# A two-layer attention and expert kernel: row fill in spaced pieces, and another order for the second attention's steps

## The chip, the cores and the metric

The kernel runs on one core of a Trainium2 chip, as one program. Five engines work side by side and wait for each other by semaphores: PE (matrix products; its weight loads are shown as PEld), DVE (vector), ACT (activation functions), POOL (GpSimd) and SP (which here only issues DMAs). The metric is the device time of one execution in microseconds (us), lower is better. The median of three runs before was 358.49 us.

## The reference, cut to what matters

Four batches of 256 tokens, 128 features, float32. Each of the two layers is attention and then experts, each behind a layer norm, with a residual.

```python
x = x + _L0_xattn_ref(_layernorm(x), ctx_1024, ctx_1024, mask, ...)      # 16 heads, rotary, masked softmax
x = x + _L0_ffn_ref(_layernorm(x), ...)      # softmax router, top 6 of 40, 32 gated experts of width 64
x = x + _L1_xattn_ref(_layernorm(x), ctx_1024, pad, ...)                 # one head, values are the context itself
x = x + _L1_ffn_ref(_layernorm(x), ...)      # rms norm, nearest of 8 centroids: one gated expert of width 256 a token
...
# _L1_ffn_ref
xn = _rms_norm(x, scale)
ids = jnp.argmin(_dist2(xn, centroids), axis=-1)
for e in range(N_EXPERTS):
    a, g = jnp.split(jnp.einsum('bsd,dh->bsh', xn, up_w[e]), 2, axis=-1)
    y = jnp.einsum('bsh,hd->bsd', a * jax.nn.silu(g), down_w[e])
    out = jnp.where((ids == e)[..., None], y, out)
return out + skip
```

## The kernel before, in words

**Stages.** The first attention runs in 43 slots. Then comes the dense stage: the 32 routed experts are computed for all tokens, two experts of width 64 to a unit, 16 units to a group, and two groups of 512 tokens: 32 units. Then the last layer's experts: each group's 512 tokens are sorted by expert into 11 blocks of 128 rows, and each block is computed with the one expert that it belongs to.

**A unit of the dense stage.** PE forms gate and up (two products in three parts each, high and low halves of the numbers), ACT applies SiLU (L756), DVE multiplies by up (L1113) and by the routing weight that PE has spread over the partitions (L1119), ACT writes the high half (L749), POOL the low half (L598), and PE adds the down product of the unit three back. After unit 16 of a group the sum is evicted (L772) and turned by PE (the step "yT", L1243).

**Weights.** The weights come as 12 pieces of 512 KB through two rooms (`raw`). ACT's `split_weights` waits for a piece, issues the load of the next one on its own DMA queue (L633), and writes the high half (L643); POOL writes the low half (L539). Half of the 24 splits fall in the dense stage, on every second unit, each between two SiLUs.

**The steps of the second attention and the sort.** For each group: yT (add, statistics of the norm; POOL forms the root), norm2 (normalising), k1proj (keys), xT3 (turning), q1 (queries), s1 and s1_ (scores, maximum, exponentials; one batch each), pT and pT_ (turning the probabilities), pv1, oproj1 (output, statistics of the next norm), norm3, skip, xT4 (turning), dist (distances to the centroids), rank (place of each token in the blocks), rows0 to rows3 (four indirect DMAs on POOL that scatter the rows to `row_blocks` in HBM). The table `SECOND` gives the half unit of group 1 at which a step of group 0 is put in; `BESIDE_BLOCKS[0]` gives the half block of group 0 at which a step of group 1 is put in. All four engines read the same tables, and each engine works strictly in its own order: a step that waits holds back all that stands behind it on that engine.

**Rows and blocks.** `row_blocks[g]` has 1408 rows of 264 floats (1056 bytes); rows that no token fills must hold zeros and a token number out of range, so SP first fills all of it (L461) from one row that is repeated. POOL waits for both fills before the first scatter. When a group's rows have landed, SP loads them as blocks (L465, L466); PE turns them (xb0, xb1, xb2), and `block_up`, `hidden_turned` and `block_down` follow, a block's three parts in three successive iterations. The results go out by 22 indirect DMAs on POOL (L611), after all else.

Of the kernel before, what the change touches and what calls it, by code (L numbers as in the profile page):

```python
# [30 lines left out]
P = 128  # L31
# [48 lines left out]
def misc_uses():  # L80
# [6 lines left out]
    for g in range(GROUPS):  # L87
        for at in range(2 * (BLOCKS + 2)):
            uses += [t for t in block_tasks(g, at) if t[0] in MISC_READER]
# [6 lines left out]
    "k1proj": "act", "xT3": "act", "q1": "act", "s1": "act", "s1_": "act", "pT": "act", "pT_": "act", "pv1": "act",  # L96
# [9 lines left out]
SECOND = {"yT": 6, "k1proj": 7, "norm2": 7, "xT3": 9, "q1": 10, "s1": 11, "s1_": 11, "pT": 13, "pT_": 13, "pv1": 14,  # L106
          "oproj1": 16, "norm3": 17, "skip": 18, "xT4": 19, "dist": 21, "rank": 24, "rows0": 27, "rows1": 28, "rows2": 29,
          "rows3": 30}

BESIDE_BLOCKS = ({"yT": 0, "xb0": 0, "norm2": 0, "k1proj": 1, "xT3": 2, "xb1": 3, "q1": 3, "s1": 4, "s1_": 4, "xb2": 5, "pT": 6,  # L110
                  "pT_": 6, "pv1": 7, "oproj1": 8, "norm3": 9, "skip": 10, "xT4": 11, "dist": 12, "rank": 14, "rows0": 15,
                  "rows1": 15, "rows2": 15, "rows3": 15},
                 {"xb0": 0, "xb1": 1, "xb2": 3})
# [23 lines left out]
def unit_tasks(n, late):  # L137
# [4 lines left out]
    return [(name, 0) for name, at in SECOND.items() if at == 2 * u + late]  # L142


def block_tasks(g, at):

    return [(name, g if name.startswith("xb") else 1) for name, when in BESIDE_BLOCKS[g].items() if when == at]

# [12 lines left out]
def build(nc, x, ctx_t, ctx_tok, mask_q, mask_k, pad, small, rows, experts, ident, rope, sel, sort, fill, out):  # L161
    with ExitStack() as ctx:
# [87 lines left out]
        k1T = ropet[:, 0:2, :]  # L250
        halves = [t.rearrange("p (n t) -> p n t", n=2) for t in (early[:, 3584:4608], early[:, 4608:5632])]
        xT3 = [t.rearrange("p (n q) -> p n q", n=2) for t in (early[:, 2560:3072], wT[:, :].bitcast(F32))]
        q1T = [early[:, 3072:3584].rearrange("p (n q) -> p n q", n=2), ropet[:, 2:4, :]]
# [47 lines left out]
        in_sort, filled, rows_out, out_rows = (sem(n) for n in ("in_sort", "filled", "rows_out", "out_rows"))  # L301
# [77 lines left out]
        def _(sp):  # L379
# [80 lines left out]
            for g in range(GROUPS):  # L460
                sp.dma_start(row_blocks[g], fill.to_broadcast([BLOCKS * P, ROW])).then_inc(filled, 16)  # L461
# [7 lines left out]
        def _(pool):  # L469
# [92 lines left out]
            def late_task(name, b):  # L562
# [11 lines left out]
                if name == "rank":  # L574

                    pool.wait_ge(skip_normed, 2 * (b + 1))
# [6 lines left out]
                if name.startswith("rows"):  # L583
                    t = int(name[-1])
                    if t == 0:
                        pool.wait_ge(filled, 16 * GROUPS)
# [17 lines left out]
            for at in range(2 * (BLOCKS + 2)):  # L604
                for name, b in block_tasks(0, at):
                    late_task(name, b)
# [966 lines left out]
```

## Time and profile before

| what | before |
|---|---|
| runs, us | 358.49, 359.38, 353.95 (median 358.49) |
| the profiled execution, us | 355.64 |
| its span, first to last instruction | 353.8 |
| PE busy | 269.3 (76%) |
| DVE, POOL, ACT busy | 206.7, 144.3, 141.9 |
| chain that ended last, by engine | PE 44%, DMA 19%, DVE 18%, POOL 7% |
| mean granted clock of PE | 0.88 of full |

The page is of one execution. Busy PE counts matrix products whose ends are modelled, so a busy PE need not be at its peak. The chain of waits is followed back from the last instruction: at each step to what released it. PE's clock has two levels here, 1.2 and 2.4 GHz; a value between is the mean of a stretch.

### The profile page before, as it was taken

To read this page: it belongs to the slowest core of one execution; us is meant where nothing else is said; L and a number is where in the kernel's file an instruction comes from. 1 tells how busy PE (TensorE), PEld (TensorE's weight loads), DVE (VectorE), ACT (ScalarE), POOL (GpSimd) and SP (SyncE) were. 2 spreads that over 40 slices of the span, in tenths; PEclk is the share of its full clock that TensorE was granted. 3 is DMA by queue.
4 is the path that set the end of the run, shared out by engine and by line. 5 is a ranking of instruction groups with operands and counts; after the bars stand their busy time and mean duration, and the time that the engine had idled before them with its cause. 6 is when DMAs were issued, how large, how long until landed. Compare 5 with 4: busy or idle time off the path is not lost.

```text
span 353.8 us, 4575 instructions
## 1 busy us (share of the span) xinstructions
PE 269.3 (76%) x1460; PEld 173.7 (49%) x1480; DVE 206.7 (58%) x530; ACT 141.9 (40%) x260; POOL 144.3 (41%) x172
## 2 busy tenths in 40 slices
PE   3639888999999897975729968968952967793991
PEld 1423344454454544643517745747631555672781
DVE  4716695576686556863824575365863335583582
ACT  1100044453456676408144544822521563141440
POOL 6364032131214240834447781453671001157674
PEclk9965589999999999998969998996997789678896
DMA  7799917047202204999941100000016000016000
GB/s 215 199 154 198 233 27 206 19 118 122 62 2 62 75 7 52 72 119 76 83 115 51 33 37 0 0 0 2 0 46 187 0 0 0 2 39 212 12 20 10
DMA packets 16151, 25.37 MB, mean 72 GB/s; under 512 B 2080, under 2 KB 12520, under 8 KB 15616
## 3 DMA queue, kind: packets, MB, share of 16 engines
q1 hardware_dynamic: 13312, 17.17, 27.7%
q10 hardware_dynamic: 1728, 6.29, 6.2%
q0 software_dynamic: 1088, 1.61, 1.4%
q8 instruction: 12, 0.20, 0.2%
q14 instruction: 11, 0.09, 0.1%
HBM read 21.30 MB, written 7.59 MB: 82 GB/s over the span
## 4 chain that ended last, share of the span: by engine, by line
PE 44%; DMA 19%; DVE 18%; POOL 7%; issue 5%; ACT 4%; SPq 1%; ACTq 0%; another core or an unknown queue 0%; DVEq 0%; POOLq 0%
PE psum L1175 39%; DMA late<-experts 11%; DVE negmax L1096 3%; DMA big<-qk_scratch 2%; POOL parts L598 2%; DMA row_blocks<-late,place_i 1%; DMA early<-row_blocks 1%; DMA late<-row_blocks 1%; PE psum L1285 1%; PE psum L1458 1%; PE psum L1218 1%; DMA late<-ctx_t 1%; DVE xn L985 1%; DVE stats L814 1%; POOL big L598 1%
## 5 line engine op out<-in xcount | busy, mean ns | idle before, releaser
L1175 PE MATMUL psum<-xs,ws 128*128 128x512 f32 x204 | 62.6, 447 | 0.0
L1096 DVE TENSOR_REDUCE negmax<-psum 128x4 f32<-128x1024 f32 x32 | 39.1, 1222 | 21.7 <-PE psum L1175 21.6
L1175 PEld LDWEIGHTS psum<-xs,ws 128*128 128x128 f32 x204 | 41.0, 206 | 8.5 <-issue 0.5
L719 ACT ACTIVATE early<-psum 128x1024 f32<-128x1024 f32 x32 | 32.7, 1023 | 30.7 <-PE psum L1175 30.6
L1175 PE MATMUL psum<-maskb,id 128*128 128x512 bf16 x115 | 39.5, 419 | 4.8 <-DVE negmax L1096 3.5
L1113 DVE TENSOR_TENSOR early<-early,psum 128x512 f32<-128x512 f32 x32 | 21.9, 684 | 36.0 <-ACT early L756 35.8
L598 POOL TENSOR_TENSOR parts<-early,parts 128x512 fp32r<-128x512 f32 x21 | 26.9, 1283 | 36.5 <-ACT parts L749 36.3
L1175 PE MATMUL psum<-big 32*128 32x256 f32 (+1 forms) x256 | 35.1, 355 | 6.3 <-DMA big<-qk_scratch 6.3
L1175 PEld LDWEIGHTS psum<-big 32*128 32x128 f32 (+1 forms) x256 | 21.0, 203 | 37.3 <-issue 30.0
L1175 PE MATMUL psum<-big,ws 128*128 (+1 forms) x124 | 26.1, 340 | 7.6 <-POOL big L598 6.9
L756 ACT ACTIVATE early<-psum 128x512 f32<-128x512 f32 x32 | 19.1, 597 | 28.1 <-PE psum L1175 28.0
L539 POOL TENSOR_TENSOR ws<-late,ws 128x512 fp32r<-128x512 f32 x12 | 15.2, 1270 | 30.3 <-ACT ws L643 30.3
L1119 DVE TENSOR_TENSOR early<-early,psum 128x512 f32<-128x512 f32 x32 | 22.0, 687 | 8.9 <-PE psum L1175 2.7
L1175 PE MATMUL psum<-parts,ws 128*128 128x512 f32 x66 | 20.6, 425 | 7.0 <-POOL parts L598 6.8
L1175 PEld LDWEIGHTS psum<-big,ws 128*128 128x128 f32 x124 | 18.9, 204 | 10.6 <-ACT parts L749 7.1
L1175 PE MATMUL psum<-big,xs 128*128 x48 | 19.5, 525 | 3.9 <-DVE xs L1034 3.9
L784 ACT ACTIVATE early<-psum 128x256 f32<-128x256 f32 x22 | 8.4, 384 | 25.0 <-PE psum L1175 24.9
L1175 PEld LDWEIGHTS psum<-parts,ws 128*128 128x128 f32 x66 | 12.4, 195 | 11.5 <-ACT big L749 4.8
L1175 PE MATMUL psum<-early,vaug 128*32 128x256 f32 x256 | 17.1, 385 | 0.3
L1141 DVE TENSOR_TENSOR early<-early,psum 128x256 f32<-128x256 f32 x22 | 9.2, 418 | 13.1 <-ACT early L784 9.8
L643 ACT CAST big<-late 128x512 fp32r<-128x512 f32 x12 | 7.4, 616 | 22.1 <-DMA late<-experts 19.1
L539 POOL TENSOR_TENSOR big<-late,big 128x512 fp32r<-128x512 f32 x12 | 15.6, 1298 | 0.0
(233 smaller groups left out, 482.3 us busy)
## 6 DMA issues: line engine op xcount, KB each, us to landing
late<-experts ACTq DMA_DIRECT2D x12, 512.0 KB, 3.8
big<-qk_scratch SPq DMA_DIRECT2D x24, 128.0 KB
row_blocks<-fill SPq DMA_DIRECT2D x2, 1452.0 KB, 35.2
qk_scratch<-parts SPq DMA_DIRECT2D x16, 128.0 KB, 2.8
big<-qk_scratch SPq DMA_DIRECT2D x16, 64.0 KB
early<-sel SPq DMA_DIRECT2D x2, 512.0 KB, 8.1
early<-row_blocks SPq DMA_DIRECT2D x1, 924.0 KB, 7.3
late<-row_blocks SPq DMA_DIRECT2D x1, 924.0 KB, 6.3
```

The source lines that it names most:

```text
L539: nc.gpsimd.tensor_tensor(ws[:, 1, :], src, ws[:, 0, :].bitcast(F32), ALU.subtract).then_inc(wsplit, 1)
L598: nc.gpsimd.tensor_tensor(hs(n)[:, 1, :], h32[:, n % 2, :], hs(n)[:, 0, :].bitcast(F32), ALU.subtract).then_inc(lo_ready, 1)
L643: nc.scalar.copy(ws[:, 0, :], src).then_inc(whi_ready, 1)
L719: nc.scalar.activation(probs[:, t % 4, :, :, :], psum[:, b_bank(t):b_bank(t) + 2, :].rearrange("p r (k q) -> p r k q", k=QT), ACT.Exp).the ...
L756: nc.scalar.activation(sg[:, n % 2, :], psum[:, n % 2, :], ACT.Silu).then_inc(silu_ready, 1)
L784: nc.scalar.activation(sg[:, n % 2, 0:HID], psum[:, n % 2, 0:HID], ACT.Silu).then_inc(blk_silu, 1)
L814: last = nc.vector.bn_stats(stats[:, t // 2, t % 2, :], src(t))
L1096: nc.vector.tensor_reduce(negmax[:, b % 2, :, :].rearrange("p t (r j) -> p r t j", r=2)[:, :, :, j], psum[:, bank:bank + 2, :].rearrange(" ...
L1113: nc.vector.tensor_tensor(sg[:, n % 2, :], sg[:, n % 2, :], psum[:, 2 + n % 2, :], ALU.mult).then_inc(up_read, 1)
L1119: nc.vector.tensor_tensor(h32[:, n % 2, :], sg[:, n % 2, :], psum[:, 4, :], ALU.mult).then_inc(hidden_ready, 1)
L1141: nc.vector.tensor_tensor(h32[:, n % 2, 0:HID], sg[:, n % 2, 0:HID], psum[:, n % 2, HID:2 * HID], ALU.mult).then_inc(blk_hid, 1)
L1175: return nc.tensor.matmul(o, w, r, start=start, stop=stop, skip_group_check=True)
```

## The change

The fill of `row_blocks` is cut into 11 pieces of 128 rows for each group. Each piece is issued by SP when the gates of one more unit are done (group 0's pieces in units 0 to 10, group 1's in units 16 to 26), each group's on its own semaphore. A piece is written as 16 runs of 8 rows, from a source that holds 128 rows.

`SECOND` puts the steps one unit apart, most in the second half of a unit; both groups' key projections move to the dense stage. `BESIDE_BLOCKS` gives each engine its own place for a step: group 1's steps up to oproj1 now stand before block 0 on all engines, the later ones among the first blocks. Group 0's rows are scattered after the last unit, group 1's beside the blocks of group 0. The result scatters of group 0 are issued among the blocks. DVE instead of ACT evicts pT_, ACT normalises for the skip sum in one step ("dist") instead of two, and PE reads the blocks' weight addresses ahead of the last down product, and ahead of group 1's turned blocks.

```diff
-SECOND = {"yT": 6, "k1proj": 7, "norm2": 7, "xT3": 9, "q1": 10, "s1": 11, "s1_": 11, "pT": 13, "pT_": 13, "pv1": 14,
...
+SECOND = {"yT": 7, "norm2": 9, "xT3": 11, "q1": 13, "s1": 15, "s1_": 15, "pT": 17, "pT_": 17, "pv1": 19, "oproj1": 21,
+          "norm3": 23, "skip": 24, "xT4": 25, "dist": 27, "rank": 29}
+KEYS_AT = (5, 6)
...
+                  "oproj1": (0, 0, 0, 0), "norm3": (1, 1, 1, 1), "skip": (2, 2, 2, 2), "xT4": (4, 4, 3, 3),
+                  "xb1": (5, 5, 5, 5), "dist": (6, 6, 6, 6), "rank": (8, 8, 8, 6), "xb2": (11, 11, 11, 11), "rows": (8, 8, 8, 8)},
...
             for g in range(GROUPS):
-                sp.dma_start(row_blocks[g], fill.to_broadcast([BLOCKS * P, ROW])).then_inc(filled, 16)
+                for j in range(BLOCKS):
+                    sp.wait_ge(gates_done, UNITS * g + j + 1)
+                    sp.dma_start(row_blocks[g][P * j:P * (j + 1), :].rearrange("(a r) c -> a (r c)", a=16),
+                                 fill.rearrange("(a r) c -> a (r c)", a=16)).then_inc(filled[g], 16)
...
+            def rows_to_blocks(g):
+
+                pool.wait_ge(filled[g], 16 * BLOCKS)
+                pool.wait_ge(acc4_ready, g + 1)
+                pool.wait_ge(place_ready, g + 1)
+                for t in range(4):
+                    nc.gpsimd.indirect_dma_start(row_blocks[g], bass.IndirectOffsetOnAxis(ap=place_i[:, g, t:t + 1], axis=0),
...
+            rows_to_blocks(0)
             for at in range(2 * (BLOCKS + 2)):
...
+                for name, b in block_tasks(0, "pool", at):
+                    if name == "rows":
+                        rows_to_blocks(1)
+                    else:
+                        late_task(name, b)
+                if at >= 9 and at % 2 == 1 and (at - 9) // 2 < BLOCKS:
+                    block_out(0, (at - 9) // 2)
...
-                elif name in ("pT", "pT_"):
-                    evict(task, pT1[b][int(name == "pT_")], m.rearrange("p (k q) -> p k q", k=QT))
+                elif name == "pT":
+                    evict(task, pT1[b][0], m.rearrange("p (k q) -> p k q", k=QT))
...
+                elif name == "pT_":
+                    nc.vector.tensor_copy(pT1[b][1], m.rearrange("p (k q) -> p k q", k=QT)).then_inc(misc_dve, 1)
...
+            for n in range(N_DENSE - DOWN_LAG, N_DENSE - 1):
+                down(n)
+            weight_at = weights_of(0)
+            down(N_DENSE - 1)
...
-        "sort": sort_tables(), "fill": np.where(np.arange(ROW) == 2 * D, 4.0 * T, 0.0).astype(np.float32)[None]}
+        "sort": sort_tables(), "fill": np.tile(np.where(np.arange(ROW) == 2 * D, 4.0 * T, 0.0).astype(np.float32), (P, 1))}
```

On SP, at the end of its queue, before: the two fills (`row_blocks<-fill`) after the wait for the last exponentials, then the block loads.

```order
L447 DMA big<-maxrow 1x8x256
L458 DMA sortc<-sort 128x316
L461 DMA row_blocks<-fill 1408x264 [waits exps_done]
L461 DMA row_blocks<-fill 1408x264
L465 DMA early<-row_blocks 128x4x264 [waits rows_out]
L466 DMA early<-row_blocks 128x7x264
```

And now:

```order
L452 DMA big<-maxrow 1x8x256
L463 DMA sortc<-sort 128x316
L468 DMA row_blocks<-fill 16x2112 [waits gates_done,exps_done]
L468 DMA row_blocks<-fill 16x2112 [waits gates_done] x21
L473 DMA early<-row_blocks 128x4x264 [waits rows_out]
L474 DMA early<-row_blocks 128x7x264
```

Two DMAs have become 22, each behind a wait for one more unit, and the block loads stand behind all of them.

On PE, from the last down products (`parts,ws`) to the first blocks (`big,xs`, block_up), before; `id,early` after the down products is yT and then xb0, `late,sm` is k1proj, `id,xn` xT3:

```order
L1175 MATMUL psum<-parts,ws 128x512 x6
L1243 MATMUL psum<-id,early 128x128 x4
L1285 MATMUL psum<-id,early 128x128 x4
L1433 TENSOR_LOAD weight_i
L1175 ISA
L1175 MATMUL psum<-big,xs 128x512
L1175 ISA
L1175 MATMUL psum<-big,xs 128x512 x2
L1175 MATMUL psum<-late,sm 128x512
L1247 MATMUL psum<-id,xn 128x128 x4
```

And now, up to pv1 (`ctxn,ctxk` and `ctxnT,ctxk`); oproj1 and the first block follow. L1265 is yT, L1269 xT3, L1308 xb0, L1285 pT and pT_:

```order
L1454 TENSOR_LOAD weight_i
L1197 MATMUL psum<-parts,ws 128x512 x3
L1265 MATMUL psum<-id,early 128x128 x4
L1269 MATMUL psum<-id,xn 128x128 x4
L1197 MATMUL psum<-wT,sm 128x512
L1308 MATMUL psum<-id,early 128x128 x4
L1197 MATMUL psum<-padneg,iddiag 128x512
L1197 MATMUL psum<-ropet,xnT 128x256 x2
...
L1285 MATMUL psum<-id,maskb 128x128 x4
L1285 MATMUL psum<-id,x_in 128x128 x4
L1197 MATMUL psum<-ctxn,ctxk 128x256 x2
L1197 MATMUL psum<-ctxnT,ctxk 128x256 x2
```

All steps from xT3 to oproj1 have moved ahead of the first block; xb0 now stands between the queries and the scores.

On POOL, from the last low parts (L598) on, before:

```order
L581 TENSOR_TENSOR late<-xres,xn 128x4x128
L598 TENSOR_TENSOR parts<-early,parts 128x512
L589 DMA row_blocks<-late,place_i 1408x264
L598 TENSOR_TENSOR xs<-early,xs 128x512
L589 DMA row_blocks<-late,place_i 1408x264 x2
L598 TENSOR_TENSOR parts<-early,parts 128x512
L589 DMA row_blocks<-late,place_i 1408x264
L499 TENSOR_SCALAR veps<-mv 128x4
```

And now:

```order
L589 TENSOR_TENSOR late<-xres,xn 128x4x128
L616 TENSOR_TENSOR parts<-early,parts 128x512
L598 DMA row_blocks<-late,place_i 1408x264 x4
L507 TENSOR_SCALAR veps<-mv 128x4
L508 TENSOR_TENSOR rstd<-veps,half 128x4
```

The four row scatters of group 0 have moved behind the last low part, and the root of group 1's first norm stands right behind them.

## Rows read from the trace of the kernel before

**Rows 1.** Busy time by stretch: from, to, length, each engine (instructions), PE clock, DMA share, GB/s

```profile
137.58:197.59 60.01, 42.66 (x170) 29.77 (x172) 34.62 (x76) 25.15 (x47) 31.75 (x40) 0.91 0.74 82
197.59:266.94 69.35, 54.76 (x234) 39.00 (x236) 40.67 (x95) 31.77 (x60) 37.53 (x35) 0.93 0.05 16
266.94:273.75 6.81, 1.09 (x6) 0.72 (x5) 2.83 (x11) 0.69 (x1) 1.27 (x2) 0.66 0.73 221
273.75:324.50 50.75, 37.83 (x174) 29.37 (x174) 26.79 (x99) 19.41 (x45) 12.30 (x16) 0.80 0.09 29
327.67:346.73 19.06, 18.39 (x106) 15.22 (x106) 14.45 (x45) 8.41 (x24) 12.65 (x14) 0.92 0.06 18
```

**Rows 2.** Chain of waits, 136 to 240 us: start, length, what

```profile
139.67 20.44 DMA late<-experts
...
160.13 20.15 DMA late<-experts
```

**Rows 3.** DMA issues: line, queue, count, size, median us to landing

```profile
late<-experts ACTq DMA_DIRECT2D x12, 512.0 KB, 3.8
...
row_blocks<-fill SPq DMA_DIRECT2D x2, 1452.0 KB, 35.2
```

**Rows 4.** Waits of ACT, 136 to 196 us: for whom, total, times, longest

```profile
ACT big L643 <- DMA late<-experts: 19.1, 2, 9.8
```

**Rows 5.** Waits of PE, 136 to 196 us

```profile
PE psum L1175 <- POOL big L598: 6.9, 2, 6.7
PE psum L1175 <- POOL parts L598: 4.4, 1, 4.4
```

**Rows 6.** Stretches under the fill and under scratch reads (columns of rows 1)

```profile
139.60:150.00 10.40, 8.43 (x38) 6.23 (x40) 9.21 (x28) 5.94 (x11) 7.29 (x12) 1.00 0.94 71
78.00:84.00 6.00, 5.71 (x48) 3.28 (x48) 3.87 (x8) 2.55 (x3) 1.27 (x1) 1.00 0.93 178
```

**Rows 7.** Stretches behind PE's four long waits (columns of rows 1)

```profile
163.12:167.50 4.38, 4.38 (x11) 3.15 (x13) 1.57 (x4) 4.03 (x9) 2.33 (x2) 0.61 1.01 71
183.30:187.50 4.20, 4.20 (x10) 3.02 (x11) 1.96 (x3) 1.13 (x3) 3.84 (x8) 0.53 0.01 3
213.46:217.50 4.04, 4.04 (x13) 2.69 (x13) 2.55 (x4) 1.89 (x4) 0.00 (x0) 0.63 0.00 0
239.97:245.15 5.18, 5.18 (x15) 3.90 (x16) 2.56 (x4) 2.12 (x5) 1.26 (x4) 0.50 0.01 3
```

**Rows 8.** Waits of PE, 197 to 264 us

```profile
PE psum L1279 <- DVE late L1021: 4.7, 1, 4.7
PE psum L1247 <- DVE xn L985: 4.2, 1, 4.2
```

**Rows 9.** Chain of waits, 204 to 215 and 262 to 325 us

```profile
206.90 0.61 DVE x_in L978
...
209.22 1.05 POOL rstd L500
210.30 3.02 DVE xn L985 x4
...
281.71 2.82 PE psum L1175 x10
...
285.66 0.65 ACT x_in L683 x3
...
292.28 2.18 PE psum L1175 x8
...
294.49 0.59 ACT ropet L648
295.22 1.14 PE psum L1175 x8
...
313.06 0.19 DVE place_i L1064
...
324.50 0.66 PE psum L1285 x2
```

More of the change, by code:

```diff
@@ L141, in unit_tasks, with block_tasks @@
         return [task for b in range(B) for task in tail_tasks(SLOTS + u, b)] if late else []
-    return [(name, 0) for name, at in SECOND.items() if at == 2 * u + late]
-def block_tasks(g, at):
-    return [(name, g if name.startswith("xb") else 1) for name, when in BESIDE_BLOCKS[g].items() if when == at]
+    return [("k1proj", b) for b in range(GROUPS) if KEYS_AT[b] == 2 * u + late] + [
+        (name, 0) for name, at in SECOND.items() if at == 2 * u + late]
+def block_tasks(g, engine, at):
+    k = ENGINES.index(engine)
+    return [(name, g if name.startswith("xb") else 1) for name, when in BESIDE_BLOCKS[g].items() if when[k] == at]
 def misc_index(task):
@@ L300, in build @@
         out_done = sem("out_done")
-        in_sort, filled, rows_out, out_rows = (sem(n) for n in ("in_sort", "filled", "rows_out", "out_rows"))
+        in_sort, rows_out, out_rows = (sem(n) for n in ("in_sort", "rows_out", "out_rows"))
+        filled = [sem(f"filled{g}") for g in range(GROUPS)]
         blocks_in = [[sem(f"blocks_in{g}{c}") for c in range(2)] for g in range(GROUPS)]
@@ L685, in misc_task @@
                     last.then_inc(misc_act, 1)
-                elif name in ("pT", "pT_"):
-                    evict(task, pT1[b][int(name == "pT_")], m.rearrange("p (k q) -> p k q", k=QT))
+                elif name == "pT":
+                    evict(task, pT1[b][0], m.rearrange("p (k q) -> p k q", k=QT))
                 elif name == "pv1":
                     evict(task, q1T[b][:, :, :].rearrange("p b q -> p (b q)"), m)
-                elif name in ("dist", "rank"):
+                elif name == "dist":
                     act.wait_ge(shift_ready, b + 1)
-                    a = int(name != "dist")
-                    for t in range(QT):
-                        last = nc.scalar.activation(xn[:, a, t, :], xres[:, a, t, :], ACT.Identity, bias=rms[:, 2, a, t:t + 1],
-                                                    scale=rstd[:, a, t:t + 1])
+                    for t in range(4):
+                        last = nc.scalar.activation(xn[:, t // 2, t % 2, :], xres[:, t // 2, t % 2, :], ACT.Identity,
+                                                    bias=rms[:, 2, t // 2, t % 2:t % 2 + 1], scale=rstd[:, t // 2, t % 2:t % 2 + 1])
                     last.then_inc(skip_normed, 1)
@@ L776, in _ @@
                 for i in range(BLOCKS + 2):
-                    for name, b in block_tasks(g, 2 * i):
+                    for name, b in block_tasks(g, "act", 2 * i):
                         misc_task(name, b)
@@ L1426, in _ @@
                     misc_task(*task)
-            for n in range(N_DENSE - DOWN_LAG, N_DENSE):
-                down(n)
             def weights_of(g):
```

69 lines of the change are left out of this document (31 added, 38 removed).

## The prediction

> **What bounds the kernel now.** I read the views in this order: the chain of waits, the waits behind its longest pieces, then the stretches of the program with the busy time and the granted clock of each, and last the single steps. The kernel has five stretches after the first attention [rows 1]: dense group 0, 60.01 us, in which PE is busy for 42.66; dense group 1 up to the last product and the turned sum, 69.35, PE 54.76; a gap of 6.81 until the first block; the blocks of group 0 with the second attention of group 1 among them, 50.75, PE 37.83; and the blocks of group 1, of which the steady part is 19.06. PE is what is waited for, but in none of the first four is it full. The reader should see there that the clock lies below 1 in each: part of "busy" is time at the lower of its two levels.
>
> In dense group 0 the chain holds two pieces of one kind, 20.44 and 20.15 us, back to back: two loads of expert weights [rows 2]. Twelve such loads land in 3.8 us in the median, and the two fills of the row blocks, of 1452 KB each, land after 35.2 [rows 3]. The fills are issued at the start of this stretch and the two late loads lie just under them. What they stop is ACT: it splits a weight piece between two SiLUs, and waits 19.1 us in two waits for them [rows 4]. SiLU, the gated product, POOL's low part and PE stand behind it in turn: PE's longest waits there, 6.9 and 4.4, are for POOL [rows 5]. While the fill runs, the DMA engines are full (share 0.94) at only 71 GB/s; at another time they move 178 GB/s at 0.93, in reads of the scratch, 16 runs of 8 KB each [rows 6]. The fill is small runs of 1056 bytes, one to a row.
>
> **The change part by part.** All sums are against the profiled execution, 355.64 us, of which the span is 353.8. It stands 2.85 below the median of the three runs, 358.49.
>
> *Fill in pieces.* It removes 2 DMAs of 1408 runs and adds 22 of 16 runs of 8448 bytes, 135 KB each, all on SP's queue; one is let go as a unit's gates are done. A piece takes 135 KB / 178 = 0.8 us of the engines if it goes as the scratch reads do, and 1.9 us if the fill's 71 GB/s hold [rows 6]. I take 0.8, because those reads have the same form. A unit takes 2.7 us (the 43.5 below, through 16), and ACT needs one load of 512 KB per four units: even at 1.9, four pieces and a load need 4 x 1.9 + 3.8 = 11.4 us against 10.9, so on either end the loads are late by less than 1 us. I cost the pieces at nothing; their cover is those four units, and a load that slips past it costs what it slips. SP has only the block loads behind its new waits, which need rows scattered far later. The gain: the two waits for POOL go (11.3), and the slow stretches just after them, 4.38 us at 0.61 and 4.20 at 0.53 [rows 7], give back 0.39 x 4.38 + 0.47 x 4.20 = 3.7. That is 15.0, the low end; the high end is all idle time of the stretch, 60.01 - 42.66, plus 3.7, or 21. What else PE waits for (the first attention's last steps) mostly stays, so I take 16.5, near the low end; the stretch becomes 43.5.
>
> The Trainium skill ("DMA: Bandwidth & Descriptors", section Bandwidth) speaks against cutting the fill: it asks for transfers of 1 MiB and more, and its fixed 2.0 us per DMA plus bytes over 436 GB/s gives an estimate of 5.4 us for a whole fill and 2.3 for a piece, so 11 us become 51 in all. By it the fills before could not have delayed anything by 20 us; the 35.2 us of the trace decide, and the rule would have put this term at no gain, which is the third rival below.
>
> *Steps of the second attention, one per unit.* In dense group 1 the steps stood half a unit apart. PE meets two of them too early: the transposes wait 4.2 us for the first norm and 4.7 for the second [rows 8], and the two stretches after them run at 0.63 and 0.50 of the clock [rows 7], 0.37 x 4.04 + 0.50 x 5.18 = 4.1. With one unit between step and step all that goes, 13.0, which is the high end. Against it: the second key projection comes into this stretch (about 0.5, half of a 1.14 us step [rows 9]); the norm's chain on DVE and POOL takes 3.4 us, from 206.90 to 209.22 + 1.05, and the four normalising instructions up to 3.02 more [rows 9], which is longer than a unit; and the sort ("rank") on DVE moves to the last unit but one, ahead of the final products. I keep 2.5 for these two. So 10.0 are gained, and as low end 3.
>
> *Second attention alone.* Before, block 0 began 6.81 us after the turned sum. Now the whole chain of group 1 lies there. From the chain's rows [rows 9]: statistics and root 3.4; normalising, between 0.61 (one such pass over 128x512) and 3.02, taken at 1.5 since POOL computes little beside it; three small PE steps, each like the output projection, 1.14, so 3.4; four evictions of 0.59, 2.4; both score halves 2.8; maximum and exponentials from 284.53 to 286.31, 1.8; product with the context 2.2; output projection 1.1. That is 18.6. Fourteen handoffs of about 0.07, an estimate from the gaps between those rows, make 19.6. The PE steps in it are 9.5 us at mixed clock; after the idle time PE will run part of them at the lower level, and I add 1.3: 20.9, with ends 18.6 and 28. The cost is 20.9 - 6.81 = 14.1. The scattered rows and their load run under it: the four indirect DMAs stand on POOL before that chain's root, and are out before it is asked for. PE's turned blocks stand between the projection of the queries and the scores; they would cost only if the rows came later than that, and I expect them 3 us sooner.
>
> *Blocks from there.* Stretch four had 37.83 us of PE work. Out of it go the key projection, transposes, query projection, probabilities, scores, context and output projection: 5 x 1.14 + 2.8 + 2.2 + 1.1 = 11.8 [rows 9]; 26.0 remain, at a mean clock of 0.80. Waits that stay: the second norm, some 2 us (4.7 in the other group [rows 8]), and the sort, 1. So 29. The rows of group 1 set the same time: from the place table to the first turned block were 324.50 - 313.25 = 11.3 us [rows 9], and the table is done some 17 us after block 0, 28 together. Ends: 23 (26.0 at full clock, no wait) and 38 (half of the idle time back). Gain 50.75 - 29 = 21.8. The output scatters of group 0, now among these steps on POOL, stand behind the rows of group 1 there and delay nothing.
>
> *Last group.* Its blocks follow at once; the slow clock in its 19.06 us [rows 1] is 0.08 of it, 1.5, and the load of the block weights is ahead of the rows, 0.5: gain 2.0, ends 0 and 3.
>
> **Sum.** 355.64 - 16.5 - 10.0 + 14.1 - 21.8 - 2.0 = 319.4. I forecast **320**.
>
> **Rivals.**
> *The loads stay late in part.* For it: the engines were full, and a piece is still HBM to HBM. If half of ACT's 19.1 us stays, 8 to 9 us come back: 328. Against it: the ten other loads show no such delay, and a piece is an eleventh of a fill.
> *The blocks run cold.* After the wait through the lone attention PE starts the blocks at the lower level and, with the norm's and the sort's waits close behind, does not leave it. The trace has this: the gap before the blocks has clock 0.66 [rows 1], and stretch four keeps 0.80. PE's 20.8 us of full-clock work become 41.6, in place of the 26.0 that I counted, partly under waits: +9, so 329. The Trainium skill ("TensorE: Matmul & The Clock Gate", section HAM oscillation) describes such a kernel, throttled anew after each wait. The rows on either side of a wait agree with it; how long the blocks would stay there no row tells.
> *The fill was not what held the loads.* Then 16.5 stay, and 336 comes out. Against it: the loads before and after are not late.
> *Slower: a piece is slow.* If the 16 runs of a piece go through one DMA engine, at its sixteenth of 71 GB/s, 4.4 GB/s, a piece takes 30 us; eleven in turn from 137.58 end at about 473, and the first group's rows wait for them on POOL: the end lies near 557, since 84 us follow in my sum. It becomes slower than before from about 12 us a piece on: my sum puts the turned sum at 137.58 + 43.5 + 59.35 = 240.4 and the rows are wanted some 6 us before, at 234; 36 us of gain are lost at 270, and (270 - 138) / 11 = 12. Against it: the scratch reads, also 16 runs, go at 178 GB/s in all. The Trainium skill (same DMA page, section on the increment by 16) says that a DMA spreads over as many engines as divide its slowest dimension, here all 16; the scratch reads agree.
>
> **Chances.** Forecast 0.63 (311 to 331); loads late in part 0.13; cold blocks 0.13; the fill not the cause 0.05; nothing moves, by small losses together, 0.03; slower 0.03. The range, with the ends of the costs, is **310 to 336**: below it lie only all good ends at once, above it the last three. Two per cent is about what a measurement here can tell from no change: faster 0.94, within 0.03, slower 0.03.
>
> **What would show it.** Right: all expert loads land within 6 us and ACT does not wait for one; dense group 0 in 42 to 46 us; no PE wait over 2 us at the second attention's transposes in group 1; about 21 us between turned sum and first block; no 7 us gap between the two groups' blocks. Wrong: pieces that land later than a unit; PE waiting at the turned blocks ahead of the scores; a clock at 0.5 through the blocks.

## The result and the profile after

The changed kernel takes 334.89 us in the median of four runs (331.66 to 340.81); over the kernel before it is 0.937, with an interval of 0.924 to 0.950 (the longest run of either kernel is left out of this ratio). The prediction said 320, with 310 to 336 as range: the sign and the range held, the point was 15 us too low, and the time lies outside the 311 to 331 that had a chance of 0.63. The profiled execution took 335.68 us, its span is 333.9.

The stretches of the changed kernel, as in [rows 1]: dense group 0, dense group 1 up to the turned sum, the lone second attention up to the first block, the blocks of group 0 up to group 1's turned blocks, and the steady part of the last group.

```profile
139.70:185.94 46.24, 39.03 (x170) 27.63 (x172) 34.80 (x76) 25.40 (x47) 32.06 (x40) 1.00 0.26 78
185.94:252.12 66.18, 54.75 (x236) 39.22 (x238) 41.98 (x96) 31.76 (x60) 37.48 (x35) 0.93 0.12 39
252.12:272.34 20.22, 11.48 (x44) 7.17 (x45) 6.58 (x18) 7.36 (x15) 1.27 (x2) 0.73 0.23 74
272.34:304.82 32.48, 25.74 (x134) 21.60 (x133) 23.03 (x92) 11.33 (x30) 14.77 (x18) 0.78 0.21 69
307.62:326.78 19.16, 18.49 (x106) 15.42 (x106) 14.57 (x45) 8.41 (x24) 10.60 (x12) 0.91 0.06 16
```

Dense group 0 lost 13.8 of its 60.0 us and runs at full clock. Dense group 1 lost only 3.2 of 69.35. The gap of 6.8 became 20.2, and the 50.75 behind it 32.5. The last part is as it was.

The DMA issues, to be read beside [rows 3]: a piece of the fill lands in 2.4 us in the median.

```profile
late<-experts ACTq DMA_DIRECT2D x12, 512.0 KB, 3.7
...
row_blocks<-fill SPq DMA_DIRECT2D x22, 132.0 KB, 2.4
```

No ACT wait for expert weights is left in dense group 0, and of PE's waits for POOL there, 11.3 us in [rows 5], 1.1 are left (whom for, total, times, longest):

```profile
PE psum L1197 <- POOL parts L616: 0.9, 1, 0.9
PE psum L1197 <- POOL big L616: 0.2, 1, 0.2
```

PE's waits from 186 to 252 us, in the same columns. The first two are those of [rows 8], shorter by 0.9 and 1.9 but not gone; the third stands before the last product.

```profile
PE psum L1269 <- DVE xn L1005: 3.3, 1, 3.3
...
PE psum L1302 <- DVE late L1043: 2.8, 1, 2.8
PE psum L1197 <- DVE parts L1149: 2.5, 1, 2.5
```

The stretches behind the first two waits, and one among the blocks, in the columns of [rows 7]. PE is busy through all of the last one, and its clock is at the lower level throughout.

```profile
204.00:208.70 4.70, 4.46 (x16) 3.17 (x15) 2.89 (x5) 1.69 (x3) 1.10 (x1) 0.64 0.09 29
233.60:237.00 3.40, 3.35 (x11) 2.58 (x11) 1.26 (x3) 1.34 (x3) 0.48 (x3) 0.67 0.00 0
...
278.00:290.00 12.00, 12.00 (x52) 10.81 (x53) 7.27 (x33) 4.25 (x10) 1.91 (x4) 0.50 0.00 0
```

Now the timeline around the first of those waits: start, length, engine, line, operation, and in brackets the idle time ahead of it. DVE's four normalising passes take 4.01 us, while three passes of POOL run beside them, one behind the other; PE's transposes wait until they end.

```profile
199.61 1.28 POOL L616 TENSOR_TENSOR parts<-early,parts 128x512 fp32r<-128x512 f32 x1
...
199.68 4.01 DVE L1005 TENSOR_SCALAR xn<-x_in,mv,rstd 128x128 f32<-128x128 f32 x4 [0.19 <-POOL rstd L508]
...
200.85 1.27 POOL L547 TENSOR_TENSOR big<-late,big 128x512 fp32r<-128x512 f32 x1
202.08 1.27 POOL L616 TENSOR_TENSOR xs<-early,xs 128x512 fp32r<-128x512 f32 x1
...
203.83 0.63 PE L1269 MATMUL psum<-id,xn 128*128 128x128 f32 x4 [3.26 <-DVE xn L1005]
```

The lengths of the four (in ns: shortest, median, longest) tell more: three take 1.30 us each, hardly more than a pass of POOL (1.27), and one takes 0.33.

```profile
L1005 DVE TENSOR_SCALAR xn<-x_in,mv,rstd x4: 333/1302/1304, 199.7 to 203.3; 128x128 f32<-128x128 f32 x4
```

The four passes of the second norm take 3.02 us, beside two of POOL:

```profile
229.71 3.02 DVE L1043 TENSOR_SCALAR late<-xres,mv,rms 128x128 f32<-128x128 f32 x4
```

In the lone attention, where POOL has nothing else to do, the same four passes of group 1 take 1.11 us:

```profile
255.73 1.11 DVE L1005 TENSOR_SCALAR xn<-x_in,mv,rstd 128x128 f32<-128x128 f32 x4 [1.48 <-POOL rstd L508]
```

### The profile page after: what moved, and what is told of

Read it like the earlier page. It is cut to its first block, busy times and chain, and to the rows that moved or that the text cites. A ratio compares the mean times of both kernels' runs of the same rounds, so it can differ in the third digit from the quotient of the medians.

```text
span 333.9 us, 4598 instructions
## 1 busy us (share of the span) xinstructions
PE 264.9 (79%) x1460; PEld 170.7 (51%) x1480; DVE 208.5 (62%) x532; ACT 140.8 (42%) x258; POOL 144.7 (43%) x172
## 4 chain that ended last, share of the span: by engine, by line
PE 51%; DVE 20%; DMA 8%; ACT 6%; POOL 5%; issue 5%; SPq 2%; DVEq 0%; POOLq 0%; ACTq 0%
PE psum L1197 45%; DMA big<-qk_scratch 4%; DMA qk_scratch<-parts 2%; DVE negmax L1118 2%; DVE early L1141 2%; DVE early L1135 2%; DMA pvT<-mask_k 2%; DVE xn L1005 2%; PE psum L1479 2%; PE psum L1308 1%; POOL parts L616 1%; ACT L776 1%; ACT early L776 1%; PE psum L1240 1%; DVE stats L834 1%
## 5 line engine op out<-in xcount | busy, mean ns | idle before, releaser
L1197 PE MATMUL psum<-xs,ws 128*128 128x512 f32 x204 | 59.2, 427 | 0.0
L1197 PEld LDWEIGHTS psum<-xs,ws 128*128 128x128 f32 x204 | 38.4, 194 | 8.4 <-issue 1.1
L1135 DVE TENSOR_TENSOR early<-early,psum 128x512 f32<-128x512 f32 x32 | 21.8, 682 | 24.4 <-ACT early L776 24.3
L1197 PE MATMUL psum<-big,ws 128*128 (+1 forms) x124 | 25.2, 332 | 0.9 <-DVE ws L1168 0.7
L1197 PE MATMUL psum<-big,xs 128*128 x48 | 17.9, 492 | 1.7 <-DVE xs L1056 1.7
L526 POOL TENSOR_TENSOR parts<-qk,parts 128x256 fp32r<-128x256 f32 x8 | 5.8, 728 | 25.8 <-ACT parts L684 25.8
L1197 PEld LDWEIGHTS psum<-maskb,id 128*128 128x128 bf16 x128 | 9.5, 101 | 11.5 <-DVE negmax L1118 4.9
```

Source lines behind the costliest of these rows:

```text
L526: nc.gpsimd.tensor_tensor(qks[:, b % 2, t, 1, :], qk[:, t, :], qks[:, b % 2, t, 0, :].bitcast(F32), ALU.subtract).then_inc(qks_ready, 1)
L1135: nc.vector.tensor_tensor(sg[:, n % 2, :], sg[:, n % 2, :], psum[:, 2 + n % 2, :], ALU.mult).then_inc(up_read, 1)
L1197: return nc.tensor.matmul(o, w, r, start=start, stop=stop, skip_group_check=True)
```

## The experiments

Whole times of one kernel differ by up to 12 us between executions; in the profiles the first attention ends anywhere from 136 to 148 us, in kernels that are the same up to there. The stretches behind it are steadier: dense group 0 took 46.2 us in eight of the ten profiles that share its code here (47.2 and 47.4 in the others), group 1, where unchanged, 65.2 to 67.4, and the lone attention with the blocks up to group 1's turned blocks, where unchanged, 52.6 to 52.8 in four kernels and 54.3 and 54.6 in two. So the stretches are compared, and the medians stand beside them.

### The fill: four kernels

**One part alone**: the kernel before, with the pieces only.

```diff
-                sp.dma_start(row_blocks[g], fill.to_broadcast([BLOCKS * P, ROW])).then_inc(filled, 16)
+                for j in range(BLOCKS):
+                    sp.wait_ge(gates_done, UNITS * g + j + 1)
+                    sp.dma_start(row_blocks[g][P * j:P * (j + 1), :].rearrange("(a r) c -> a (r c)", a=16),
+                                 fill.rearrange("(a r) c -> a (r c)", a=16)).then_inc(filled[g], 16)
```

> The kernel before, with the row fill in 22 spaced pieces and nothing else of the change. Theory (the fill's short runs hold the expert loads, and with them ACT, POOL and PE): both waits of ACT for expert weights go, dense group 0 falls from 60.0 us to about 46 (the changed kernel has 46.2), all later stages stay, 343 to 345 us. Rival (the rest of the change also shortened dense group 0): 60 us becomes 50 or more there, 348 or above. Rival (the fill is not the cause): 357.

346.43 us, 0.959 of before (0.948 to 0.969). Dense group 0 and dense group 1:

```profile
145.86:192.10 46.24, 39.10 (x173) 27.63 (x172) 34.81 (x76) 25.39 (x47) 32.06 (x40) 1.00 0.28 78
192.10:261.37 69.27, 54.83 (x238) 38.95 (x236) 40.69 (x95) 31.73 (x60) 37.59 (x35) 0.93 0.12 37
```

The first is the changed kernel's 46.24 to the last digit, the second the 69.35 of before. So the pieces give all of the 13.8 us there, and nothing else in the change touches that stretch.

**The same part undone**: the changed kernel with the two whole fills.

```diff
-                for j in range(BLOCKS):
-                    sp.wait_ge(gates_done, UNITS * g + j + 1)
...
+                sp.dma_start(row_blocks[g], fill[0:1, :].to_broadcast([BLOCKS * P, ROW])).then_inc(filled[g], 16)
```

> The changed kernel with the two whole fills of before (1408 runs of 1056 bytes each, from one repeated row, issued after the last exponentials). Theory: two expert loads land after some 20 us again, dense group 0 is back at 58 to 60 us, the total 347 to 349. Rival (fill not the cause): 335.

351.78 us (0.983 of before, 0.973 to 0.992). Dense group 0:

```profile
147.69:206.87 59.18, 43.55 (x173) 30.35 (x172) 34.66 (x76) 25.16 (x46) 31.75 (x40) 0.88 0.73 83
```

And ACT's wait in it (for whom, total, times, longest):

```profile
ACT big L661 <- DMA late<-experts: 17.8, 2, 9.2
```

The wait of [rows 4] is back, and with it 13 us in this stretch. (The whole is above the 347 to 349 expected; in the profiled execution the first attention ended at 147.7 us, 8 later than in the changed kernel's.)

**Spacing or size of runs.** One kernel keeps the spacing and takes short runs, the other keeps the long runs and issues all at once:

```diff
-                    sp.dma_start(row_blocks[g][P * j:P * (j + 1), :].rearrange("(a r) c -> a (r c)", a=16),
-                                 fill.rearrange("(a r) c -> a (r c)", a=16)).then_inc(filled[g], 16)
+                    sp.dma_start(row_blocks[g][P * j:P * (j + 1), :], fill[0:1, :].to_broadcast([P, ROW])).then_inc(filled[g], 16)
```

```diff
-                    sp.wait_ge(gates_done, UNITS * g + j + 1)
```

> The changed kernel, the 22 pieces spaced as they are, but each as 128 runs of 1056 bytes from one repeated row. Theory A (spacing is what frees the loads): at the old fill's 71 GB/s a piece holds the engines 1.9 us of a unit's 2.9, loads land within 8 us, ACT waits for none of them or under 1 us, 334 to 337 us. Theory B (the size of the runs is what counts): loads land after 10 us and more, ACT waits for them 5 us or more, 340 us and above.

> The changed kernel, 22 pieces of 16 runs of 8448 bytes as they are, but issued back to back with no wait for units. Theory A (spacing frees the loads): 2.9 MB at the 178 GB/s of the scratch reads hold the engines for 16 us, the first load in that time is late by up to 10, ACT waits 3 to 10 us, 338 to 345 us. Theory B (size of the runs): the loads share with long runs and land within 8 us, ACT waits for none, 334 to 337.

337.25 and 338.60 us. With the short runs, dense group 0, and the fill's DMA issues (the last figure is the time to landing):

```profile
141.50:187.73 46.23, 39.10 (x173) 27.64 (x172) 34.80 (x76) 25.39 (x47) 32.06 (x40) 1.00 0.29 78
```

```profile
row_blocks<-fill SPq DMA_DIRECT2D x22, 132.0 KB, 3.4
```

And the same with all at once:

```profile
135.95:182.15 46.20, 39.06 (x173) 27.62 (x172) 34.79 (x76) 25.38 (x46) 32.06 (x40) 1.00 0.33 101
```

```profile
row_blocks<-fill SPq DMA_DIRECT2D x22, 132.0 KB, 3.2
```

Neither does harm, and ACT waits for no load in either. Theory A held for the short runs and fell for the rush, where theory B held; the whole times don't decide it (338.60 is in theory A's range), the waits and the stretches do. Only both together, short runs and all at once, stopped the loads, in the two whole fills: either half of the edit would have been enough. Short runs in 22 pieces without spacing were not tried, so whether the size of one DMA plays a part stays open.

### Dense group 1: spacing, POOL and the sort

**Steps half a unit apart again.**

```diff
-SECOND = {"yT": 7, "norm2": 9, "xT3": 11, "q1": 13, "s1": 15, "s1_": 15, "pT": 17, "pT_": 17, "pv1": 19, "oproj1": 21,
-          "norm3": 23, "skip": 24, "xT4": 25, "dist": 27, "rank": 29}
+SECOND = {"yT": 6, "norm2": 7, "xT3": 9, "q1": 10, "s1": 11, "s1_": 11, "pT": 13, "pT_": 13, "pv1": 14, "oproj1": 16,
+          "norm3": 17, "skip": 18, "xT4": 19, "dist": 21, "rank": 24}
```

> The changed kernel with the steps of the second attention half a unit apart in dense group 1, in the places they had before (without the row scatters, and with both key projections early). The stretch from the first SiLU of group 1 to the turned sum was 69.35 us before and is 66.2 in the changed kernel. Theory A (one unit a step was worth only the 3 us that the two kernels differ by): 68 to 70 us there, the whole 2 to 4 us longer than the changed kernel. Theory B (the spacing was worth the 10 us of the prediction, and another part of the change lost 7 of them): 74 to 77 us there. Theory C (the later sort costs what the spacing gains): under 66 us there.

346.03 us. The stretch, and PE's two waits in it:

```profile
187.39:258.81 71.42, 56.11 (x240) 39.87 (x238) 40.16 (x96) 31.79 (x60) 36.20 (x34) 0.90 0.11 32
```

```profile
PE psum L1269 <- DVE xn L1005: 5.0, 1, 5.0
PE psum L1302 <- DVE late L1043: 4.6, 1, 4.6
```

71.4 against 66.2: the spacing is worth 5.2 us (4.0 to 6.2 by the spread above), between theories A and B. About 2 of them are lost again against the 69.35 of before; the second key projection, which this kernel has and the one before had not in this stretch, is one thing that came in.

**POOL stands while DVE normalises.**

```diff
                     inv_sqrt_group(ln_index(2, b))
+                    if b == 0:
+                        pool.wait_ge(normed, 2 * B + 1)
...
                     rms_factor(b)
+                    if b == 0:
+                        pool.wait_ge(x4_ready, 1)
```

> The changed kernel, where POOL, after the root of group 0's first norm and after the root of its second, waits until DVE has normalised, and only then goes on with the low parts. Theory A (DVE's four normalising passes take 4.0 and 3.0 us because POOL's passes over 128x512 run beside them; alone they take 1.1): each falls to 1.1 us, PE's waits for them, 3.3 and 2.8, fall under 0.6, the slow clock behind them (4.7 us at 0.64, 3.4 at 0.67) goes, group 1 to the turned sum takes 58 to 61 us in place of 66.2. Theory B (statistics, root and handoffs are longer than a unit, whatever POOL does): PE still waits over 2 us at each, 65 to 67 us. Theory C (POOL's low parts come late, PE waits for them in place of the norms): 64 us or more, with waits of PE for POOL.

334.52 us in the median (326.79 to 339.25), where the changed kernel has 334.89: the whole does not show what the stretch does. The timeline at the first norm:

```profile
206.60 1.11 DVE L1009 TENSOR_SCALAR xn<-x_in,mv,rstd 128x128 f32<-128x128 f32 x4 [0.19 <-POOL rstd L508]
...
207.79 1.81 POOL L620 TENSOR_TENSOR parts<-early,parts 128x512 fp32r<-128x512 f32 x1 [1.23 <-DVE xn L1009]
207.86 0.63 PE L1273 MATMUL psum<-id,xn 128*128 128x128 f32 x4 [0.37 <-DVE xn L1009]
```

The stretch, and the part of it behind the first norm:

```profile
192.87:254.03 61.16, 54.70 (x240) 38.40 (x238) 37.58 (x96) 31.79 (x60) 37.91 (x35) 0.94 0.14 43
206.00:211.00 5.00, 4.63 (x22) 3.12 (x21) 3.99 (x10) 3.29 (x6) 3.77 (x4) 1.00 0.10 27
```

Theory A, nearly to its number. The passes fall to 1.11 us, PE's two waits to 0.4 and 0.9 (the second stays above the 0.6 asked for), the clock behind the first stays at 1.00, and the stretch is 5.0 us shorter than in the changed kernel, although POOL starts a low part later. The Trainium skill ("SBUF — State Buffer", section SBUF: two separate sides) says that DVE, in some of its forms, and GpSimd lock a port pair against each other for a whole instruction; these rows agree, 4.01 against 1.11.

**The sort's second half later.** The kernel above, and the weight addresses after the last low part; PE reads them behind the turned sum.

```diff
-                    then(nc.vector.tensor_tensor(so_end, so_first, so_n, ALU.add))
...
+                    if b == 1:
+                        sort_weights(b)
...
                                             ALU.subtract).then_inc(last_lo_ready, 1)
+            sort_weights(0)
```

> The kernel where POOL stands while DVE normalises (61.2 us from the first SiLU of group 1 to the turned sum), and where besides the second half of group 0's sort (the blocks' weight addresses, five small DVE instructions, 2.0 us beside POOL) stands behind the last low part, and PE reads the addresses after the turned sum. Theory A (the sort stands in the way of the last unit, whose products PE waits for 2.5 us): the last unit's two gated products come 1.7 to 2.0 us sooner, the stretch takes 58.5 to 60 us. Theory B (the last unit is held by something else, ACT or POOL): 61 us.

328.75 us, 0.922 of before (0.913 to 0.931). The stretch, and PE's wait that was 2.5:

```profile
186.11:243.86 57.75, 52.99 (x240) 37.33 (x238) 36.33 (x96) 31.83 (x60) 37.63 (x35) 0.97 0.14 43
```

```profile
PE psum L1207 <- DVE parts L1158: 0.8, 1, 0.8
```

57.75 us: 3.4 below the kernel with POOL's wait alone, more than theory A asked for. Not all of it is the sort's. The five instructions that moved took 2.0 us. The place table, which stands ahead of them, came 52.7 us after group 1's first SiLU there and 51.4 here, and nothing of the edit stands ahead of it. What differs ahead of it is PE's clock, 47 us into the stretch (the kernel with POOL's wait alone, then this one):

```profile
240.00:242.00 2.00, 2.00 (x6) 1.29 (x4) 0.96 (x9) 0.94 (x2) 0.00 (x0) 0.50 0.00 0
```

```profile
233.24:235.24 2.00, 2.00 (x14) 1.41 (x13) 1.58 (x10) 1.10 (x2) 0.44 (x1) 1.00 0.00 0
```

So some 2 us are the sort's and 1.3 are not shown to be.

### The lone attention, the blocks and the clock

**Group 1's second attention among the blocks again**, by the table of before for all engines ("yT", "xb0", "norm2" at 0, "xT3" at 2, and so on to "rows" at 15).

```diff
-                  "s1": (0, 0, 0, 0), "s1_": (0, 0, 0, 0), "pT": (0, 0, 0, 0), "pT_": (0, 0, 0, 0), "pv1": (0, 0, 0, 0),
+                  "s1": (4, 4, 4, 4), "s1_": (4, 4, 4, 4), "pT": (6, 6, 6, 6), "pT_": (6, 6, 6, 6), "pv1": (7, 7, 7, 7),
...
```

> The changed kernel with group 1's second attention among the blocks of group 0, at the half blocks of before, on all engines. From the turned sum to group 1's turned blocks the kernel before took 57.6 us (6.8 and 50.8) and the changed one takes 52.7 (20.2 and 32.5). Theory A (standing alone is worth the difference of the two): 57 to 59 us here. Theory B (as predicted, it is worth 7.7 us): 60 us and more. Theory C (the key projection's move and the row order gave it, not the standing alone): 53 us.

341.12 us. From the turned sum to group 1's turned blocks:

```profile
261.92:317.26 55.34, 36.86 (x176) 29.53 (x176) 29.80 (x110) 18.71 (x44) 16.41 (x20) 0.78 0.17 56
```

55.3 against 52.7 (20.22 and 32.48): 2.6 us, between theories C and A. But two other kernels that are unchanged in this stretch took 54.3 and 54.6, so by these profiles the standing alone is worth between 0.7 and 2.7 us. The other 2.2 of the difference to 57.6 come from the rest of the change.

**PE kept busy**, first in the two waits among the blocks only, then in every wait from the last down product on. The products are extra and no result reads them.

```diff
+            def hold(count):
+
+                for _ in range(count):
+                    mm(psum[:, 4, :], id16[:, :], id16[:, :].unsqueeze(1).to_broadcast([P, 4, P]))
...
+                    if g == 0 and i == 1:
+                        hold(7)
                     if 1 <= i <= BLOCKS:
                         hidden_turned(BLOCKS * g + i - 1)
+                    if g == 0 and i == 1:
+                        hold(8)
```

The second kernel keeps these 7 and 8 and adds (`hold` is given the bank as well there):

```diff
+            HOLD = {"yT": 3, "xT3": 20, "q1": 3, "pT": 2, "pT_": 3, "pv1": 4, "oproj1": 3}
...
+            hold(0, 10)
             down(N_DENSE - 1)
...
+                        if g == 0 and i == 0:
+                            hold(0, HOLD.get(task[0], 0))
                         misc_task(*task)
```

> The changed kernel with 7 and 8 products of the unit matrix (bf16, 512 columns, into a bank that nothing reads then) on PE in its two waits among the first blocks of group 0 (1.7 and 1.9 us); they are extra work that no result needs. In the changed kernel PE is busy all through 278 to 290 us at a granted clock of 0.50. Theory A (the two waits let the clock fall, and the slow blocks hold back group 1's sort and rows): the clock stays near 1, the place table comes 4 to 6 us sooner, and so do group 1's turned blocks and the end. Theory B (the norm and the sort on DVE and POOL set the pace): the place table comes less than 1.5 us sooner whatever the clock does.

> The changed kernel with products of the unit matrix (bf16, 512 columns, into banks that nothing reads then) on PE in every wait from the last down product of group 1 to the first blocks of group 0: 10 before that product, 3 before the turned sum, 20 before the turned norm, 2 to 4 before each later step up to the output projection, 7 and 8 in the two waits among the blocks. They are extra work that no result needs, at most as long as the waits that they fill, at full clock. Theory A (the waits of the lone attention bring the clock down, and it is the low clock that makes the lone attention and the first blocks longer than need be): the clock stays near 1 from 252 to 290 us, the lone attention takes 17 to 18.5 us in place of 20.2, the stretch from there to group 1's turned blocks 26 to 29 in place of 32.5. Theory B (the low clock comes whatever PE does, or the chain of norm, root and sort sets the pace): 52 us or more for the two together, against 52.7. Theory C (the extra products get in the way): over 54.

334.86 and 333.15 us. With the two places only, the low clock came elsewhere, ahead of the products and behind the next wait:

```profile
270.00:274.00 4.00, 3.23 (x10) 2.27 (x10) 0.00 (x0) 1.84 (x2) 0.00 (x0) 0.50 0.00 0
...
278.00:282.00 4.00, 4.00 (x25) 2.65 (x23) 2.60 (x8) 0.51 (x2) 2.81 (x5) 1.00 0.00 0
...
286.00:290.00 4.00, 2.41 (x12) 2.02 (x13) 3.69 (x21) 0.48 (x3) 0.49 (x1) 0.60 0.02 4
```

From the turned sum (250.72) to the turned blocks (305.61) it took 54.9 us, more than the 52.7 and no less than in the two other kernels unchanged there, and the place table came 39.4 us after the turned sum where it was 38.4. So this run shows no gain; and as the clock did not stay near 1, it does not tell theory A from theory B, by which the pace is DVE's and POOL's. In all waits (the lone attention, then the same with the blocks):

```profile
259.99:278.25 18.26, 16.66 (x80) 9.09 (x78) 6.57 (x18) 7.27 (x15) 1.27 (x2) 1.00 0.25 82
259.99:308.13 48.14, 41.46 (x225) 28.37 (x224) 30.03 (x110) 18.10 (x44) 16.29 (x20) 0.96 0.24 78
```

The clock is 1.00 through the lone attention and the two together take 48.1, 4.6 less. That is above theory A's 43 to 47.5, but far from 52. Part of it is paid ahead: with ten products before the last down product, dense group 1 took 67.8 us, where the kernels unchanged there took 65.2 to 67.4.

**All of it, and then the last group too.** The first joins the two kernels before it (with 3 products ahead of the last down product), the second adds:

```diff
+                        if task == ("xb0", 1):
+                            hold(0, 10)
                         misc_task(*task)
+                        if task == ("xb0", 1):
+                            hold(0, 8)
```

> The last two together: POOL stands while DVE normalises, the weight addresses come later, and PE is kept busy with products of the unit matrix in its waits from the last down product on. If the two theories hold, group 1 takes 58.5 to 60 us, the lone attention 17 to 18.5, the stretch to group 1's turned blocks 26 to 29, and the whole is 10 to 15 us shorter than the changed kernel: 320 to 325. If keeping PE busy gives nothing, 327 to 330.

> The kernel with all three (POOL stands while DVE normalises, the weight addresses later, PE kept busy in its waits from the last down product on), and in the same way 10 products before group 1's turned blocks and 8 behind them. In the kernel without these PE waits there 2.3 and 1.7 us and runs from 296 to 304 us at a granted clock of 0.56 to 0.59; from the turned blocks to the end it took 29.4 us. If the waits bring the clock down: the clock stays near 1 there, and that stretch takes 26.5 to 28 us, the whole 322 to 324. If the clock falls anyway, or the last blocks wait for DVE: 29 us, and 325.

325.21 us (0.909 of before, 0.900 to 0.917) and 324.29 (0.911, 0.907 to 0.916): the fastest kernels here, some 10 us below the changed one. In the first, dense group 1 takes 56.8 us, the lone attention 19.8 (above the 18.5 at most that was expected) and the blocks 28.7; the last two, 48.5 together, took 52.7 (23.5 and 29.2) in the kernel without the added products, so what these give shows a second time, 4.2 us. The second kernel gains nothing that can be told over the first. From group 1's turned blocks to the end, without and with the added products:

```profile
296.14:325.50 29.36, 19.89 (x110) 16.38 (x110) 15.91 (x48) 9.30 (x25) 15.17 (x16) 0.80 0.05 12
```

```profile
295.89:323.20 27.31, 19.60 (x119) 15.17 (x117) 15.71 (x48) 9.20 (x25) 12.32 (x13) 0.93 0.04 11
```

This is as expected, but ahead of the turned blocks the products cost more than that: from block 0 to there it took 32.4 us, against 28.7. The timeline there:

```profile
289.06 0.68 PE L1207 MATMUL psum<-big,ws 128*128 x4 [0.33 <-DVE ws L1178]
...
292.05 4.00 PE L1207 MATMUL psum<-id 128*128 128x512 bf16 x10 [2.32 <-issue]
...
295.89 0.60 PE L1318 MATMUL psum<-id,late 128*128 128x128 f32 x4
```

The ten products wait for nothing, and still start 2.32 us after the last block product. Between the two PE only reads the 11 weight addresses of group 1. So the gap of 2.45 us ahead of group 1's turned blocks in the changed kernel is not a wait for rows: it is this read. (The rows' first load was issued there at 297.72 and landed 3.8 us later, at 301.5; PE's last product ahead of the gap ended at 302.4.) The traces have the read itself, once for each group; here in the kernel before and in the changed one (lengths in ns: shorter, mean, longer; then the two starts in us):

```profile
L1433 PEldq TENSOR_LOAD <-weight_i x2: 1513/2202/2890, 270.9 to 324.5; - x2
```

```profile
L1454 PEldq TENSOR_LOAD <-weight_i x2: 1662/2237/2812, 246.2 to 301.8; - x2
```

Group 1's read is the longer one in both. Before, it began with the turned blocks, at 324.5, and was over when ACT and DVE had these in place and the first block began, at 327.67: it cost next to nothing. The change put it ahead of the turned blocks, where nothing hides it.

The Trainium skill ("Runtime: NRT & Kernel Launch", section Instruction fetch mechanics) gives about 200 ns for a register loaded from HBM, by which 11 would be an estimate of 2.2 us; the addresses here are read from SBUF, and their 1.5 to 2.9 us lie around it. A read some blocks earlier, and products only behind the turned blocks, were not tried.

## Why the prediction was right or wrong, point by point

**Fill in pieces (-16.5, low end 15.0): -13.8.** The place and the mechanism were right: one part alone gives it, undoing it takes it back. The slow clock was sized right: PE's busy time falls from 42.66 to 39.03, 3.6, where 3.7 was put. The step that failed is "the two waits for POOL go (11.3)": 1.1 of them is left, and all idle time falls from 17.35 to 7.21, that is 10.1, so even the low end was too high, and nothing came of the 1.5 above it. The prediction put the harm on short runs; the runs show that short runs do none when they are spaced.

**Steps one per unit (-10.0): -3.2.** This is the term that was mis-sized, and nearly half of the missing 15 us. "With one unit between step and step all that goes" is the step that failed. Of the normalising I took "up to 3.02" as its length and kept 2.5 for it and the sort together. But 3.02 was no length, it was a collision: beside POOL the passes take 4.0 and 3.0, alone 1.1 (the kernel in which POOL stands: 5.0 us). For the lone attention the prediction had seen this, and put the same passes at 1.5 "since POOL computes little beside it"; here it did not. The sort ahead of the last products cost some 2 more (the kernel with its second half later is 3.4 shorter, 1.3 of it by the clock ahead of the sort), and with both out of the way the stretch takes 57.75, where I had forecast 59.35.

**Second attention alone (+14.1): +13.4.** Right, 20.2 against 20.9, and in part by luck: the clock was 0.73 here, but the same steps took 21.9 to 23.9 us in three other kernels, at 0.57 to 0.63, and 18.3 at 1.00 with PE kept busy, so it weighs more than the 1.3 us put for it. Of the 7.7 us that this term and the next were to give together, 4.9 came (57.6 to 52.7), and the run with the steps among the blocks leaves 0.7 to 2.7 of them to the standing alone.

**Blocks (-21.8): -18.3.** 32.5 us in place of 29. PE's work was sized right, 25.7 us at a mean clock of 0.78, where 26.0 at 0.80 had been put. So the rival of the cold blocks added nothing to the forecast: PE did run 12 us at 0.50, but about as much low clock was in the 26.0 already. (Kept busy, PE saved 4.6 us over this and the lone attention.) The last product ended 30.0 us after the first block began, and the first rows landed after 29.2, where 28 had been put for both. The step that failed is "the rows of group 1 set the same time": the rows had landed 3.3 us before they were turned. What stood in the way was the read of the addresses, 2.45 of the 3.5 us missing; I had put its place "ahead of the rows" as a gain of 0.5.

**Last group (-2.0): -0.2.** From group 1's turned blocks to the end it took 29.1 us, before 29.3 (324.50 to 353.8): behind the turned blocks PE still waits, and runs at 0.50 and 0.64 of the clock from 304.82 to 312 us. Of the 0.5 for the addresses 0.4 came (3.17 to 2.80 us from the turned blocks to the first block), at the price of 2.45 ahead. Kept busy there, 27.3.

The errors are 2.7, 6.8, -0.7, 3.5 and 1.8; the first attention ended 2.1 later than in the profile before. Together 16.2, against 333.9 - 317.6 = 16.3 between the span and the forecast's. All but one erred on the same side. The largest took as gone a wait that the edit only shortens; the next took as a gain a read that the edit brings into PE's way. That the time still lies in the range is luck in part: its upper end, 336, was the time without any gain from the fill, and the time came near it by other shortfalls, the largest of which no rival had named.

Of the list of what would show it: no ACT wait for loads, some 21 us to the first block and no 7 us gap were right; 46.2 lies just outside 42 to 46; "no PE wait over 2 us at the transposes" was wrong, with 3.3 and 2.8. Of the signs of being wrong, a clock at 0.5 in the blocks came for 12 of their 32 us.

## What to carry to other kernels

Before a step is given more room, ask why its instruction is long: compare the same instruction with another place in the trace where the neighbouring engine rests. A bulk write that stops other loads could be mended here by longer runs or by spreading it, and it need not be both. Where PE waits again and again, the clock behind the waits is a cost of its own, and cheap products that nobody reads can be shorter than what they save, if they stand where the wait is for another engine and not for PE's own reads. Such a read of registers is best left where its engine has to wait anyway: moved ahead "to be early", it can come to stand in the way.

## What the runs showed of the hardware

- DVE's four passes over 128x128 from SBUF took 1.11 us with POOL at rest, 3.02 and 4.01 beside its passes. A small one was held as well: the same instruction of the sort on 128x8 elements, for group 0 beside POOL's low part (244.12 to 245.38 us) and for group 1 with POOL at rest, in the changed kernel. Not all are: the reduction of 128x64 elements took 0.22 us both beside POOL (243.03) and without it (289.60).

```profile
244.35 1.06 DVE L1087 TENSOR_TENSOR rt_ws<-rt_ws 128x8 f32<-128x8 f32 x1
...
290.40 0.16 DVE L1087 TENSOR_TENSOR rt_ws<-rt_ws 128x8 f32<-128x8 f32 x1
```

- PE, busy without a break by its records, stayed at the lower clock for 12 us (278 to 290).
- 11 addresses read into PE's registers took 1.5 to 2.9 us; where PE had no wait to hide the read, it stood without a product for 2.3 to 2.45 us (group 1's read, the longer one).
